# Routed leaf networks: the last three tree levels decided inside groups of one chunk, half-array products, spare weights issued by SyncE, paced row transfers

**Profile.** One profiled execution on the slowest core, in us unless ns is written; L12 is line 12 of the kernel. 1 busy time (PEld: TensorE's weight loads), 2 busy tenths in 40 slices (PEclk: granted clock), 3 DMA queues, 4 the chain that ended last, 5 costly groups with the idle time before them and its releaser, 6 DMA issues. The chain is left out here.

```text
span 3027.1 us, 94474 instructions
## 1 busy us (share of the span) xinstructions
PE 2509.3 (83%) x35720; PEld 1740.9 (58%) x35720; DVE 2131.4 (70%) x3228; ACT 1802.3 (60%) x3623; POOL 1380.6 (46%) x1045
## 2 busy tenths in 40 slices
PE   5999746756463777746999999999999999999995
PEld 3777434545342343423667776776777677677674
DVE  4888576000501899946888888888888888888883
ACT  3666412323121766624777777777777777777773
POOL 2444225434132444424555555555555555555550
PEclk9999978878776889868999999999999999999997
DMA  9300004653032000002111211211111121121110
GB/s 278 77 0 0 2 15 117 185 174 106 8 110 71 1 0 0 1 15 61 26 24 45 51 24 38 55 27 24 50 46 24 38 58 24 24 56 40 24 24 27
DMA packets 114375, 149.02 MB, mean 49 GB/s; under 512 B 10848, under 2 KB 98336, under 8 KB 109600
## 3 DMA queue, kind: packets, MB, share of 16 engines
q1 hardware_dynamic: 106112, 128.74, 16.1%
q0 software_dynamic: 8192, 19.35, 2.1%
HBM read 75.11 MB, written 28.90 MB: 34 GB/s over the span
## 5 line engine op out<-in xcount | busy, mean ns | idle before, releaser
L2321 POOL TENSOR_TENSOR c<-a,bq 128x1024 f32<-128x1024 f32 x192 | 454.0, 2364 | 386.2 <-DVE bq L2377 386.2
L2331 POOL TENSOR_TENSOR qn<-c,ss 128x1024 f32<-128x1024 f32 x192 | 378.1, 1969 | 28.5 <-issue 7.1
L1971 PE MATMUL ps<-wqk,xs 128*128 128x512 f32 x768 | 374.6, 611 | 12.1 <-POOL xs L2314 8.7
L2376 DVE TENSOR_TENSOR a<-ps,tab 128x512 f32<-128x512 f32 x384 | 262.4, 683 | 28.9 <-ACT sq L2156 18.5
L2156 ACT ACTIVATE sq<-ps 128x512 f32<-128x512 f32 x384 | 223.6, 595 | 98.1 <-PE ps L1971 98.0
L2377 DVE TENSOR_TENSOR bq<-ps,tab 128x512 f32<-128x512 f32 x384 | 261.1, 680 | 0.0
L1377 POOL TENSOR_TENSOR hC<-hs,Cs 128x1024 f32<-128x1024 f32 x64 | 152.3, 2382 | 198.9 <-ACT Cs L1528 100.7
L2384 DVE TENSOR_REDUCE ss<-sq 128x16 f32<-128x1024 f32 x192 | 232.3, 1211 | 14.5 <-issue 14.5
L1971 PEld LDWEIGHTS ps<-wqk,xs 128*128 128x128 f32 x768 | 136.8, 193 | 150.8 <-issue 139.0
L1982 PEld LDWEIGHTS ps<-ident,qn 128*128 128x128 f32 x1536 | 171.9, 141 | 78.9 <-issue 66.4
L1982 PE MATMUL ps<-ident,qn 128*128 128x128 f32 x1536 | 204.5, 276 | 3.4 <-PEq L1964 3.4
(11 more groups left out here) (322 smaller groups left out, 6283.6 us busy)
## 6 DMA issues: line engine op xcount, KB each, us to landing
Ve<-Vo SPq DMA_DIRECT2D x96, 256.0 KB, 4.3
Ve<-Vo SPq DMA_DIRECT2D x96, 192.0 KB, 4.4
win_rows<-rows_q SPq DMA_DIRECT2D x24, 272.0 KB, 3.5
outs_q<-win_out SPq DMA_DIRECT2D x24, 256.0 KB, 2.4
wqk<-in_wqkv SPq DMA_DIRECT2D x6, 1024.0 KB, 5.0
leaves<-in_q_w SPq DMA_DIRECT2D x1, 4096.0 KB, 16.3
leaves<-in_k_w SPq DMA_DIRECT2D x1, 4096.0 KB, 20.6
leaves<-in_v_w SPq DMA_DIRECT2D x1, 4096.0 KB, 18.1
```

Of the source, the lines that this page charges most:

```text
L1971: nc.tensor.matmul(jobs.out(n), xs[:, t * 128:(t + 1) * 128], wqk[:, (2 * y + s) * 512:(2 * y + s + 1) * 512], start=True, stop=True).then ...
L2321: nc.gpsimd.tensor_tensor(f(c), f(a), f(bq), ALU.add).then_inc(c_ready.sem, 1)
L2331: nc.gpsimd.tensor_tensor(qn[:, t, y, :, :, :].rearrange("p h s e -> p h (s e)"), c[:, y, :, :, :].rearrange("p h s e -> p h (s e)"), spre ...
L2376: nc.vector.tensor_tensor(a[:, y, :, s, :], Zs, spread(table(0, s), H1), ALU.mult)
```

**Starting point.**

| what | value |
|---|---|
| median of three runs | 3031.01 us (3027.73 to 3031.87) |
| the profiled execution | 3029.13 us |
| its span on the core | 3027.1 us |
| busy share of the span | PE 83%, PEld 58%, DVE 70%, ACT 60%, POOL 46% |
| granted TensorE clock over the span | 0.921 |
| routed block: first logits to last gathered row's turning | from 387.7 us to 951.5 us |

**Computes.**

```python
D, LW, DEPTH = 128, 16, 8
NN, NL = 2 ** DEPTH - 1, 2 ** DEPTH
def _fff(x, nw, nb, w1, b1, w2, b2, act):
    node = jnp.zeros(x.shape[:2], dtype=jnp.int32)
    for _ in range(DEPTH):
        logit = jnp.einsum('bsd,bsd->bs', x, nw[node]) + nb[node]
        node = 2 * node + 1 + (logit > 0).astype(jnp.int32)
    leaf = node - NN
    h = act(jnp.einsum('bsd,bsdl->bsl', x, w1[leaf]) + b1[leaf])
    return jnp.einsum('bsl,bsld->bsd', h, w2[leaf]) + b2[leaf]
def _forward(x, ...):
    xn = (x - mu) / jnp.sqrt(sd + 1e-05)
    q = _fff(xn, ..., relu); k = _fff(xn, ..., relu); v = _fff(xn, ..., relu)
    att = softmax(einsum('bqd,bkd->bqk', q, k) / sqrt(D))
    y = xn + einsum('bqk,bkd->bqd', att, v)
    return y + _fff(y, ..., gelu)
```

**Modification.**

- Only the 31 upper nodes are decided ahead, for all tokens at once. The seven nodes of a chunk are decided inside the step, by a product with 32 weight columns per window (`N`), a comparison, and a bf16 product (`OH`) that scores the eight leaves. A step now has five stages of TensorE instead of three.
- The products with the leaf table take 64 of the array's 128 rows, two at a time; each product is split over two banks.
- The rank and its first slot come out of two chains of TensorE products (`RK`, `RF`), with fewer operations of VectorE after them.
- SyncE issues the spare weights, 32 transfers for each network, each with an address read from a table in SBUF; GpSimd did it with 20 indirect transfers.
- The next network's weights are loaded in eight parts between the steps (`RENEW`), where SyncE waited for one whole load before.
- Four buffers of rows and of outputs, instead of three. Rows have 128 columns instead of 136 to 152.
- Two of the first three scatters and the first two gathers wait, after each pair, for the transfers so far.

```diff
+SPARES = (0, 5, 10, 14, 19, 24, 28, 32, 32, 32, 32, 32, 32)
+RENEW = ((7, 4), (8, 5), (9, 6), (10, 7), (11, 0), (13, 1), (15, 2), (17, 3))
...
@@ SyncE
-                        sp.wait_ge(*filled(f"X{t - 3}"))
-                        sp.wait_ge(*filled(f"OH{t - 3}"))
+                        sp.wait_ge(*filled(f"X{t - NROWS}"))
...
-                def renew(n, last):
-                    sp.wait_ge(*filled(f"O{last}"))
-                    R.load_set(core, sp, n, R.again)
-                    sp.wait_ge(R.again, 32 * (n - 1))
+                def spare(n, i):
+                    g, w, s = i // 8, i % 4, R.set_of(n)
+                    if i == 0:
+                        sp.wait_ge(spare_ready, n + 1)
+                    if i % 8 == 0:
+                        sp.wait_ge(*filled(f"O{n * WG + g}.1"))
+                    if i % 8 < 4:
+                        row = sp.value_load(wrow[0:1, n, 4 * g + w:4 * g + w + 1])
+                        sp.dma_start(R.w[s][:, 4 * g + w, :], d[f"{NETS[n]}_w"][bass.ds(row, 128), :]).then_inc(spare_in[g], 16)
+                    else:
+                        row = sp.value_load(trow[0:1, n, 4 * g + w:4 * g + w + 1])
+                        sp.dma_start(R.tab[s][32 * w:32 * w + 32, g, :], d[f"{NETS[n]}_tabr"][bass.ds(row, 32), :]).then_inc(spare_in[g], 16)
+                def renew(n, g):
+                    sp.wait_ge(*filled(f"O{(n - 2) * WG + (g if 4 <= g else 8 + g)}.1"))
+                    R.load_group(core, sp, n, g)
+                def step(t, lo, hi):
+                    if t < hi:
+                        fetch(t)
+                    s = t - NROWS - 4
+                    if lo <= s < hi:
+                        put(s)
+                    n, g = net_of(s), s % WG
+                    if lo <= s < hi and SPARES[g] < SPARES[g + 1]:
+                        for i in range(SPARES[g], SPARES[g + 1]):
+                            spare(n, i)
+                    for after, part in RENEW:
+                        m = s - after
+                        if m % WG == 0 and m // WG in (0, 1):
+                            renew(m // WG + 2, part)
...
@@ TensorE
-                        last = nc.tensor.matmul(out(name)[:, j * NLEAF:(j + 1) * NLEAF], A[:, tile(2 * k + j)], R.nw[n][:, :], start=True, stop=True)
+                        last = nc.tensor.matmul(out(f"L{n}")[:, i * NCHUNK:(i + 1) * NCHUNK], A[:, tile(i)], R.top[:, n, :], start=True, stop=True)
...
+                    for s, n, g, at, wt, tab in stage(1):
+                        if g == 0 and n >= 2:
+                            pe.wait_ge(R.again[R.set_of(n)], 16 * 2 * 8)
+                        if g >= 8:
+                            pe.wait_ge(spare_in[g - 8], 16 * 8 * (n + 1))
...
+                            last = nc.tensor.matmul(out(f"N{s}")[32 * w:32 * w + 32, tile(w)], wt[:, 4 * at + w, 256:WROW],
+                                                    xw[:, s % 4, tile(w)], start=True, stop=True, tile_position=(0, 32 * w))
...
+                        nc.tensor.matmul(out(f"OH{s}"), agree_b[:, :], node[:, s % 2, :], start=True, stop=True).then_inc(sem_filled(f"OH{s}"), 1)
...
-                        nc.tensor.matmul(out(f"H{s}"), tab[:, at, 0:128], oh[:, s % 3, :], start=True, stop=False)
+                            nc.tensor.matmul(out(f"H{s}.{j}")[:, 0:T], tab[q, at, 0:128], oh[q, s % 3, j * T:(j + 1) * T],
+                                             start=True, stop=False, tile_position=(64 * j, 0))
...
-                            nc.tensor.matmul(o, oh[:, s % 3, tile(w)], tab[:, at, 128:256], start=True, stop=False)
+                                nc.tensor.matmul(out(f"O{s}.{w // 2}")[:, tile(w % 2)], oh[q, s % 3, tile(w)], tab[q, at, 128:256],
+                                                 start=True, stop=False, tile_position=(64 * (w // 2), 0))
...
@@ GpSimd
+                        if pause and i % 2 == 1:
+                            pool.wait_ge(scattered[n], 16 * (i + 1))
...
@@ VectorE
-                    for lv in range(1, DEPTH):
+                    for lv in range(1, 5):
...
-                    nc.vector.tensor_reduce(xtok[:, :, D + 8 * (n % 3):D + 8 * (n % 3) + 8],
-                                            src[:, :, :].rearrange("p g (c j) -> p g j c", j=8), axis=AX.X, op=ALU.add)
...
+                        nc.vector.tensor_scalar(node[:, s % 2, :], out(f"N{s}"), thr, None, ALU.is_gt).then_inc(sem_drained(f"N{s}"), 1)
...
+                        nc.vector.tensor_scalar(oh[:, s % 3, :], out(f"OH{s}"), 0.0, None, ALU.max).then_inc(sem_drained(f"OH{s}"), 1)
```

More of the change, by code:

```diff
@@ L659 @@
 NTILE = NTOK // 128
-ROW = [D + 8 * (i % 3 + 1) for i in range(4)]
+WROW = 256 + 32
+NROWS, NOUTS = 4, 4
+SPARES = (0, 5, 10, 14, 19, 24, 28, 32, 32, 32, 32, 32, 32)
+RENEW = ((7, 4), (8, 5), (9, 6), (10, 7), (11, 0), (13, 1), (15, 2), (17, 3))
 class Routed:
@@ L668, in __init__ @@
         sb = lambda *a: core.sb(ctx, *a)
-        self.nw = [sb(f"nw_{n}", [128, NLEAF]) for n in NETS]
-        self.nb = [sb(f"nb_{n}", [128, NLEAF]) for n in NETS]
-        self.w = [sb(f"leaves_{i}", [128, NCHUNK, 2 * 128]) for i in range(2)]
+        self.top, self.top_b = sb("top_w", [128, 4, NCHUNK]), sb("top_b", [128, 4, NCHUNK])
+        self.thr = sb("node_thr", [128, 4, NCHUNK + 8])
+        self.w = [sb(f"leaves_{i}", [128, NCHUNK, WROW]) for i in range(2)]
         self.tab = [sb(f"leaftab_{i}", [128, NCHUNK // 4, 2 * 128]) for i in range(2)]
-        self.zero = sb("zero_row", [128, ROW[2]])
-        self.rows = [nc.dram_tensor(f"rows_{n}", (NSLOT, ROW[i]), F32, kind="Internal").ap() for i, n in enumerate(NETS[:3])]
+        self.zero = sb("zero_row", [128, D])
+        self.rows = [nc.dram_tensor(f"rows_{n}", (NSLOT, D), F32, kind="Internal").ap() for n in NETS[:3]]
         self.outs = [nc.dram_tensor(f"outs_{n}", (NSLOT, D), F32, kind="Internal").ap() for n in NETS[:3]]
         self.loads, self.zeroed, self.zero_set = core.sem("routed_loads"), core.sem("routed_zeroed"), core.sem("routed_zero_set")
-        self.again = core.sem("routed_again")
-        self.total = 16 * (8 + 4)
+        self.again = [core.sem(f"routed_again{i}") for i in range(2)]
+        self.total = 16 * (3 + 4)
     def set_of(self, n):
@@ L695, in load @@
         for i in range(3):
[L696 removed]
+            sp.dma_start(self.rows[i].rearrange("(p w) r -> p w r", p=128), spread(self.zero[:, :], NWIN)).then_inc(self.zeroed, 16)
 def routed0(core):
@@ L711, in routed0 @@
                Bf[:, :].rearrange("p (i e) -> p i e", e=D)]
[L712 to L717, removed]
+        rows = sb("win_rows", [128, NROWS, 4, D])
+        xw, hid = sb("win_x", [128, 4, 512]), sb("win_hid", [128, 2, 512])
@@ L718, in routed0 @@
+        ow, oh = sb("win_out", [128, NOUTS, 512]), sb("win_leaf", [128, 3, 512])
+        node = sb("win_node", [128, 2, 512], BF16)
+        kst = sb("rank_consts", [128, 4 * NCHUNK + 2 * NSPARE + 4 + 2 * 128])
+        first, ones_c, chunk_no = (kst[:, i * NCHUNK:(i + 1) * NCHUNK] for i in range(3))
+        fours = kst[:, 3 * NCHUNK:3 * NCHUNK + 7]
+        k0 = 4 * NCHUNK
         limits, spare_no = kst[:, k0:k0 + NSPARE - 1], kst[:, k0 + NSPARE:k0 + 2 * NSPARE]
         k0 += 2 * NSPARE
-        quarter, row8, lane = kst[:, k0:k0 + 4], kst[:, k0 + 4:k0 + 5], kst[:, k0 + 5:k0 + 6]
@@ L721, in routed0 @@
[L721 to L726, removed]
+        quarter, earlier, agree = kst[:, k0:k0 + 4], kst[:, k0 + 4:k0 + 132], kst[:, k0 + 132:k0 + 260]
@@ new lines, in routed0 @@
+        earlier_b, ones_b, mean_b, agree_b = (sb(n, [128, 128], BF16) for n in ("earlier_b", "ones_b", "mean_b", "agree_b"))
+        first_b = sb("first_b", [128, NTILE, NCHUNK], BF16)
+        t1, t2 = (sb(n, [128, NTILE, NCHUNK]) for n in ("rank_t1", "rank_t2"))
+        place1 = sb("place", [128, NTILE])
+        spares, spares_to, delta = (sb(n, [128, NCHUNK]) for n in ("spares", "spares_to", "delta"))
+        cid, four, tix, pick = sb("cid", [128, NSPARE]), sb("four", [128, NSPARE]), sb("tix", [128, 4]), sb("pick", [128, 4, 4])
@@ L732, in routed0 @@
         centered, squared, scaled, h_ready, xn_ready, xt_ready = (sem(n) for n in ("centered", "squared", "scaled", "h", "xn", "xt"))
[L733 to L736, removed]
+        chunk_ready, slot_ready, spare_ready = sem("chunks"), sem("slots"), sem("spares")
@@ L737, in routed0 @@
+        scattered, fetched, spare_in = [sem(f"scattered{n}") for n in range(4)], [sem(f"fetched{n}") for n in range(4)], [sem(f"spares_in{g}") for g in range(4)]
+        win_in, win_out = [sem(f"win_in{j}") for j in range(NROWS)], [sem(f"win_out{j}") for j in range(NOUTS)]
+        x_ready, node_bits, oh_ready, hid_ready, out_ready = (sem(n) for n in ("win_turned", "win_nodes", "win_leaves", "win_hid", "win_evicted"))
         qk_ready, mx_ready, e_ready, P_ready, PT_ready, y_ready, yt_ready = (sem(n) for n in ("qk", "mx", "e", "P", "PT", "y", "yt"))
@@ L744, in routed0 @@
```

(160 more changed lines are left out.)

250 lines of the change are left out of this document (129 added, 121 removed).

**After the run.** New time over old: 0.9646, so faster.

The kernel after takes 2921.39 us (median of eight runs, 2913.03 to 2930.58) against 3029.23 us for the kernel before on the same chips. The ratio is 0.9646 with a 95% interval of 0.9631 to 0.966: about 108 us faster. The profiled execution took 2913.23 us, its span is 2911.3 us.

What follows compares the result with a forecast made beforehand. No engine was taken as full: the routed block's chain sets nearly all of the end. The terms 27 + 15 + 75 + 35 - 15 - 20 = 117 us gained gave 2914 us, range 2865 to 2965 us.

Steps and rivals of the forecast that it cites:

- The waits, 75 us: TensorE's waits for spare tables (44.5 us) and rows of `k` and `v` (23.5 and 21.9): spread transfers save 75 us.
- The head and `f`'s routing, 27 and 15 us: Routing about 20 us shorter per network: the steps open some 27 us earlier, `f` gains about 15 us more.
- The steps, 35 us gained: In the 48 steps, cheaper table products save about 0.7 us in a step, 35 us in all.
- halved, less the new product: Table products' busy 75.9 and 56.2 us over 48 steps halve, less the new product: about 0.7 us in a step.
- Two more stages, 15 us lost: In the step pipeline, filling and emptying two more stages costs some 15 us.
- SyncE's 32 transfers, 20 us lost as a guess: SyncE's 32 spare transfers per network, with address reads, and the renewal running beside other transfers: 5 us per network, 20 in all.
- The strongest way to a slower kernel: Each address read holds SyncE over 2 us, each network loses 40 us or more: 3040 us; chance of slower 0.07.

**Why the prediction was right, with a term that had the wrong sign.**

The time lies 7 us from the predicted 2914 us, inside the range of 2865 to 2965 us. That it lies so near is luck: the sum held errors that offset each other. What made the kernel faster are two things: TensorE's waits for transferred rows and tables fell from 89.9 us (45.4 for rows of `k` and `v`, 44.5 for spare tables) to 18.0 us, and the routing on VectorE ahead of the scatters became shorter, which brought the first step 38.6 us and `f`'s stretch 23.3 us. Against that stood steps that became 24 us longer. The sum, 72 + 38.6 + 23.3 - 24 = 110 us, is what the block ends earlier by in the traces.

- **The waits, 75 us: right.** 72 us went. Both causes brought waits back when undone. With GpSimd issuing the spare weights again, behind the fourth step and with one wait for all of them, the waits for tables were 95.4 us instead of 19.0 (both without the pauses between scatters and gathers) and the kernel 74 us slower. The price of an issue can't have made it, as GpSimd's 20 issues for a network took 25 us and SyncE's 32 took 35; that leaves the later start and the wait for all, which no run parts. For the rows, the trace before shows the hold-up itself: behind `v`'s weights, issued at 559.59 and 560.14 us, SyncE issued nothing until rows of `k` at 581.05 us, and TensorE's wait of 21.07 us ended at 584.02 us. With the weights renewed in one piece, for which SyncE waits, the kernel was 19 us slower, and rows of `k` and `v` were waited for again, 10.4 us of the former 45.4. That the fourth row buffer took away the rest is likely, but no run shows it.
- **The head and `f`'s routing, 27 and 15 us: right in kind, too small.** The prediction took 20 us for each network and let the third network's routing open the steps. On VectorE a network's routing fell from 41.4 to 16.9 us, by 24.5. And before as after, the routing of the first two networks and only the start of the third's stand ahead of the first step: the first's stretch fell from 41.1 to 24.6 us, the second's by 24.5 us, and the part of the third's stretch that lies ahead of the step stayed near 10 us (9.1 and 10.3). The head gave 38.6 us, `f`'s stretch 23.3. With the work of the three lower levels put back on VectorE the kernel took 51 us more. The rest of this gain, some 11 us, is left to the fewer logits and the shorter rank; no run put these back alone.
- **The steps, 35 us gained: wrong, with the wrong sign.** The step that failed is "halved, less the new product". It was to make each step 0.7 us shorter, and the step became 0.5 us longer, 4.97 us instead of 4.46. The table products over half the array do run side by side: where each pair was made twice, a further pair cost 0.22 us, no more than one whole-array product. But the passages between half-array and whole-array products, which the prediction put at nothing, cost about 0.2 us each. In one step the hidden layer's products take 0.63 us where 0.43, half of the whole-array 0.86, would be work; the whole-array products behind them take 1.09 instead of 0.89 us, and those between the two pairs of the outputs 0.64 instead of 0.45. There are six such passages in a step. They eat what the pairing saves, about 0.86 us, and 0.31 us more; that is 1.17 us for six. With the whole array for all table products the step was 4.66 us instead of 4.97; the kernel was then about 9 us faster by the ratios, whose intervals just overlap, and its block 6.5 us shorter in the trace. The new node and leaf products, 0.36 and 0.23 us in that run for the 0.34 us of the product they replaced, add 0.25 us, of which the other products give back 0.05; that is the rest of the way from 4.46 us. The Trainium skill says in TensorEngine Tiling (Array Packing), section Tiling Modes, that a change of the tiling mode, unlike a change of tile, drains TensorE; this trace agrees, with its 0.2 us.
- **Two more stages, 15 us lost: did not occur.** From the first to the last step of `q`, `k`, `v`, beyond the steps and the waits, there are 17 us before (256.72 - 36 x 4.46 - 79.1) and 14 to 19 us after (214.41 - 36 x 4.96 - 17.2, with or without a first wait of 4.5 us for VectorE). Much of both is steps that ran slower right behind a wait. Before, the step behind the 21.07 us wait for rows of `k` took 6.90 us instead of 4.46, at a granted clock of 0.50 over its first 4 us and of 1.00 again in the next step; the five long waits for rows and tables of `q`, `k` and `v` lengthened the steps behind them by 2.0 to 2.9 us each. So a wait of TensorE cost more than its own length.
- **SyncE's 32 transfers, 20 us lost as a guess: no cost seen beyond the 18.0 us of waits already counted.** Four of them in a row show the price of one, address read and issue:

```profile
488.13 3.18 SPq L829 DMA_DIRECT2D leaves<-in_q_w  x4
...
505.44 0.51 SPq L697 DMA_DIRECT2D leaves<-in_v_w  x1
505.99 0.56 SPq L699 DMA_DIRECT2D leaftab<-in_v_tabp  x1
```

  The four stand some 0.9 us apart, the two transfers without an address read 0.55 us; so a read adds about 0.4 us. The strongest way to a slower kernel, as the prediction named it, needed over 2 us for each read.

Pacing the scatters and gathers, which the prediction gave no term, is worth nothing: without it the ratio was 0.964 against 0.9646.

A shorter or longer step moves the time by less than itself. With whole-array products 15 us of TensorE's time went and the waits for tables rose by 9; with a pair of products added in two places of each step 21 us came, the waits for tables fell by 7, and the block ended 12.5 us later. When the steps ahead of the spare ones get shorter, TensorE waits longer for the spare tables.

**What to carry to other kernels.**

Price the passages, not only the products. Here half-array products that alternated with whole-array ones of 128 and 256 columns lost 0.31 us in a step, while a further pair next to another cost half of its whole-array price; so they can pay where many stand together. When a queue's order holds up small urgent transfers behind a large one, split the large one: loading it whole, with the same bytes, cost 19 us. And a sum that comes out right is not shown right: here one term was off by 59 us, and four smaller errors on the other side made up for it.

**What the runs showed of the hardware that was not expected.**

- A passage between products over 64 and over 128 rows of the array cost TensorE about 0.2 us at a granted clock of 1.00, as the mean over the six in a step (1.17 us), and it is seen in both directions: 1.09 instead of 0.89 us ahead of half-array products, 0.63 where 0.43 was work ahead of whole-array ones.
- SyncE read an address from a table in SBUF and issued the transfer in some 0.9 us, less than GpSimd's 1.25 us for one indirect transfer.
- After 21 us without work TensorE's granted clock was 0.50, the lower of its two levels (1.2 GHz), over the first 4 us of the next step, and 1.00 in the step after; that step took 6.90 us instead of 4.46.
- Waiting after each pair of indirect transfers lengthened the gather of `q` on GpSimd from 20 to 39 us and changed the time by nothing.
